# Two terms of a planner: when the logits of the next tile are due, and what the second cut of a top-16 search waits for

## The chip, the cores and the metric

The kernel runs on one core of a Trainium2 chip. Its time is the device time of one execution in microseconds, given as the median of the runs shown. A core has five engines with instruction queues of their own: PE (TensorE, matrix products), DVE (VectorE), ACT (ScalarE), POOL (GpSimd) and SP (SyncE, which here only issues DMAs). Each engine works its queue strictly in order; between engines, and here also between dependent instructions of one engine, semaphores say when a result is there.

## The reference

Eight images of 518 x 518 x 3 are cut into 32 x 32 patches of 16 x 16; with 77 text tokens that gives L = 1101 tokens of 128 values for each. A causal attention of 8 heads follows, and then the part on which this case turns, a sparse attention in which every query keeps its 16 best keys:

```python
xs = jnp.concatenate([x, *_shift4(x)], axis=-1)
y = conv(xs, conv_w, stride 16) + conv_b                  # tokens of the image
h = layernorm(y) @ dense_w + dense_b;  h = concat([h, txt], axis=1)
h = h + attn(_layernorm(h))                               # 8 heads of 64, causal softmax
# ffn(_layernorm(h)): x + depthwise conv over tokens, qkv, 8 heads of 16, then
logits = jnp.einsum('bmd,bpd->bmp', qd * scale, kd)       # 1101 x 1101 for each head
_, idx = lax.top_k(logits, 16)
attn = softmax(einsum(q * scale, k[idx]));  out = einsum(attn, v[idx])
h = h + out @ wo_w.T + wo_b
```

## The kernel before

**Work.** A tile is 128 queries of one head against all 1101 keys. An image has 8 heads x 9 tiles = 72 tiles, the whole kernel 576. While the 72 tiles of image c are searched, the convolution and the causal attention of image c+1 are worked on the same engines; in the last image nothing of that kind is left beside the search.

**One tile.** PE computes the logits into `logit_ps`, three banks of PSUM of which there is one copy (`logits`, L1181, three matmuls). DVE then takes four passes over 1101 columns:

- `first` (L1611): MAX8, the eight largest of `logit_ps`, into `top`
- `strike` (L1618): MATCH_REPLACE8 with its small MATCH_VALUE_LOAD, copies the logits to `A` with these eight struck out. When it is done, `logit_ps` is free, and PE may write the next tile's logits
- `second` (L1623): MAX8, the next eight largest, of `A`
- `cut` (L1631): MATCH_REPLACE8 with its load, writes `M` (two buffers), in which now sixteen are struck

POOL marks the struck places in `M` (`mark`, L986 to L996), a DMA transposes it into `MT` (`turn_m`, issued by SP), and for a batch of four tiles PE makes nine `flip` (logits again, transposed, with the mask added, L1194 and L1199), ACT exponentiates each into `PT` (`weigh`, L1431), and PE sums the values in three `sum_sparse` (L1214) and turns the result back (`back`, L1020). Of the causal attention DVE has the row maxima (`rowmax`, L1572, L1577, L1582) and the inversion of row sums (`invert`, L1596), and for layer norms `stat_...` (L1542, L1543).

**Order.** Nothing decides at run time. `make_plan` lists every event with its engine, an assumed duration, a due time and the events behind which it comes. `Plan.arrange` plays this through with a clock of its own: whenever an engine is free, it takes of the events that are ready the one with the earliest due time. The sequence that comes out is each engine's program. `STEP` is the assumed time for a tile, 6.3. The edges in the plan are only for this ordering; the waits on semaphores are written in `build`, from what the data needs: `logits` n waits for `strike` n-1 (one copy of `logit_ps`), `first` for its logits, `strike` for its `first` and for `cut` n-2 (two copies of `A`), `second` for its `strike`, and `cut` for its `second` and for the transposing DMA of tile n-2. These waits are in both kernels alike.

Of the kernel before, what the change touches and what calls it, by code (L numbers as in the profile page):

```python
# [69 lines left out]
TILES = HF * NT  # L70
# [10 lines left out]
QUARTER = TILES // 4  # L81
# [66 lines left out]
class Plan:  # L148
# [5 lines left out]
    def add(self, engine, us, due, event, *behind, opens=None, closes=None, lag=0.12, long=False):  # L154

        assert event not in self.events, event
        self.events[event] = [engine, us, due, list(behind), opens, closes, lag, long]
# [85 lines left out]
def make_plan():  # L243
    plan = Plan()
    add = plan.add

    def group(event, us, due, evac, evac_us, *behind, evac_engine="ACT", evac_behind=()):

        add("PE", us, due, event, *behind, *evac_behind, opens=event)
        add(evac_engine, evac_us, due + 1.0, evac, event, *evac_behind, closes=event)  # L250

    for c in range(B):
# [5 lines left out]
        for i in range(NPT):  # L258
# [3 lines left out]
            else:  # L262
                n = OTHER.index((c, i)) - X_SLOTS
# [173 lines left out]
        for t in range(TILES):  # L437
            n = c * TILES + t
            def tile(back):
                return ((n - back) // TILES, (n - back) % TILES)  # L440
            due = s0 + t * STEP
            first = due - 2 * STEP
            add("PE", 0.65, first - 10, ("logits", c, t), ("stack", c, t // QUARTER), *([("stack_k", 0)] if n == 0 else []),
                *([("strike", *tile(1))] if n else []))
            prior = []
            if n >= TOPS:
                prior = [("mark", *tile(TOPS))]
            add("DVE", 1.31, first, ("first", c, t), ("logits", c, t), *prior)
            add("DVE", 1.38, first, ("strike", c, t), ("first", c, t), *([("cut", *tile(2))] if n >= 2 else []))
            add("DVE", 1.31, first, ("second", c, t), ("strike", c, t))  # L450
            add("DVE", 1.38, first, ("cut", c, t), ("second", c, t), *([("strike", c, t + 1)] if t + 1 < TILES else []),
                *([("turn_m", *tile(M_SLOTS))] if n >= M_SLOTS else []))
            add("POOL", 2.1, first + 5, ("mark", c, t), ("cut", c, t))
            prior = []
            if n >= MT_SLOTS:
                oc, ot = tile(MT_SLOTS)
                prior = [("flip", oc, ot // BATCH, NT - 1)]
            add("SP", 2.0, first + 6, ("turn_m", c, t), ("mark", c, t), *prior, lag=3.0)
            if t % BATCH == BATCH - 1:
                b = t // BATCH  # L460
                m = c * BATCHES + b
                for k in range(NT):
                    prior = []
                    q = NT * m + k
                    if q >= P_SLOTS:
                        o = q - P_SLOTS
                        prior = [("sum_sparse", o // NT // BATCHES, o // NT % BATCHES, o % NT // 3)]
                    group(("flip", c, b, k), 0.46, due + 0.5 * k, ("weigh", c, b, k), 0.5,
                          *[("turn_m", c, t - g) for g in range(BATCH)],
                          *([("flip", c, b, k - 1)] if k else []), evac_behind=prior)  # L470
                for third in range(3):
                    add("PE", 0.86, due + 3 + 1.5 * third, ("sum_sparse", c, b, third),
                        *([("sum_sparse", c, b, third - 1)] if third else
                          [("keep_v", c, g) for g in range(3)] +
                          ([("back", c, b - 1)] if b else [("back", c - 1, BATCHES - 1)] if c else [])),
                        *[("weigh", c, b, k) for k in range(3 * third, 3 * third + 3)],
                        opens=("sums_s", c, b), closes=(third == 2), long=True)
                add("ACT", 0.27, due + 7, ("stow", c, b), ("sum_sparse", c, b, 2),
                    *([("back", c, b - 1)] if b else [("back", c - 1, BATCHES - 1)] if c else []),
                    closes=("sums_s", c, b))  # L480
                group(("back", c, b), 0.17, due + 9, ("keep_o", c, b), 0.22, ("stow", c, b),
                      evac_behind=[("mix", c - 1)] if c else [])
# [14 lines left out]


PLAN = make_plan()
ORDER = PLAN.arrange()  # L500
NTH = {}
# [1159 lines left out]
```

## Time and profile before

| what | value |
|---|---|
| time, median of 3 runs | 3968.11 us (3966.15 to 3972.39) |
| the profiled execution's own time | 3966.15 us |
| its span, first to last instruction | 3964.3 us |
| mean granted clock of TensorE, share of full speed | 0.949 |
| DVE busy | 3560.9 us, 90% of the span |
| PE busy | 3397.9 us, 86% |
| ACT / POOL busy | 2174.0 / 2085.7 us, 55% / 53% |

The search runs from about 370 us, when the first image's tiles start, to 3933 us. Ahead of it lie the folding of the weights and the first image's attention, behind it the last image's output.

Two things about reading times here. A MAX8 or MATCH_REPLACE8 is shown with 1.29 to 1.31 us, but the next instruction may start before that is over, so the price of a pass is its distance from start to start, not its duration. In the view by stretches each busy time has the number of instructions behind it in brackets; the first of the two stretches shown below is an image in the middle, the second the last image. And a gap is only listed with a releaser where the engine stood idle between the end of one and the start of the next.

### The profile page before, as it was taken

To read this page: it belongs to the slowest core of one execution; us is meant where nothing else is said; L and a number is where in the kernel's file an instruction comes from. 1 tells how busy PE (TensorE), PEld (TensorE's weight loads), DVE (VectorE), ACT (ScalarE), POOL (GpSimd) and SP (SyncE) were. 2 spreads that over 40 slices of the span, in tenths; PEclk is the share of its full clock that TensorE was granted. 3 is DMA by queue.
4 is the path that set the end of the run, shared out by engine and by line. 5 is a ranking of instruction groups with operands and counts; after the bars stand their busy time and mean duration, and the time that the engine had idled before them with its cause. 6 is when DMAs were issued, how large, how long until landed. Compare 5 with 4: busy or idle time off the path is not lost.

```text
span 3964.3 us, 88323 instructions
## 1 busy us (share of the span) xinstructions
PE 3397.9 (86%) x31480; PEld 2164.0 (55%) x31480; DVE 3560.9 (90%) x5059; ACT 2174.0 (55%) x5587; POOL 2085.7 (53%) x4675
## 2 busy tenths in 40 slices
PE   5997998889998998989998999989988798966655
PEld 4666555556556555656555555556655455533333
DVE  3335999989998999989999899999999999989996
ACT  0774665556655666556664666556655566533222
POOL 1444555655556555565556555565555655553332
PEclk8998999999999999999999999999999899978777
DMA  6105432264334443254423542244332432243332
GB/s 93 25 10 92 73 70 51 48 123 77 60 51 92 87 73 56 50 116 71 73 53 69 106 74 54 51 102 79 63 54 44 110 66 49 49 88 75 70 57 51
DMA packets 915186, 273.20 MB, mean 69 GB/s; under 512 B 877425, under 2 KB 892226, under 8 KB 914754
## 3 DMA queue, kind: packets, MB, share of 16 engines
q1 hardware_dynamic: 902352, 263.99, 36.3%
q10 hardware_dynamic: 12402, 3.56, 0.7%
q8 instruction: 257, 4.21, 0.4%
q14 instruction: 175, 1.43, 0.1%
HBM read 78.86 MB, written 18.67 MB: 25 GB/s over the span
## 4 chain that ended last, share of the span: by engine, by line
DVE 45%; issue 21%; PE 18%; POOL 6%; SPq 5%; DMA 3%; ACT 2%; ACTq 0%; DVEq 0%; POOLq 0%
DVE top L1611 12%; DVE A L1618 11%; DVE top L1623 9%; DVE M L1631 6%; PE bank_ps L1020 3%; DVE newmax L1577 3%; DMA MT<-M 2%; SPq L843 2%; PE bank_ps L1137 2%; PE bank_ps L1194 2%; PE score_ps L1109 2%; PE bank_ps L1199 2%; PE bank_ps L1214 1%; POOL M L987 1%; DVE negmax L1572 1%
## 5 line engine op out<-in xcount | busy, mean ns | idle before, releaser
L1431 ACT ACTIVATE PT<-bank_ps 125x512 f32<-125x512 f32 x1296 | 750.4, 601 | 710.8 <-PE bank_ps L1199 708.5
L1611 DVE MAX8 top<-logit_ps 128x8 f32<-128x1101 f32 x576 | 747.3, 1297 | 24.9 <-PE logit_ps L1181 24.7
L1623 DVE MAX8 top<-A 128x8 f32<-128x1101 f32 x576 | 747.7, 1298 | 0.6
L1618 DVE MATCH_REPLACE8 A<-top,logit_ps 128x1101 f32<-128x1101 f32 x576 | 746.0, 1295 | 0.9 <-issue 0.9
L1631 DVE MATCH_REPLACE8 M<-top,A 128x1101 bf16<-128x1101 f32 x576 | 744.2, 1292 | 0.3 <-issue 0.3
L1194 PE MATMUL bank_ps<-stack 128*125 128x512 bf16 (+5 forms) x1728 | 601.9, 363 | 79.0 <-DMA MT<-M 46.4
L986 POOL TENSOR_TENSOR top<-top 128x1 f32<-128x1 f32 x576 | 119.8, 208 | 974.0 <-DVE M L1631 972.8
L987 POOL TENSOR_SCALAR M<-M 128x1000 bf16<-128x1000 bf16 x576 | 593.1, 1030 | 49.9
L1181 PE MATMUL logit_ps<-stack 128*128 128x512 bf16 (+1 forms) x1728 | 386.4, 335 | 230.0 <-DVE A L1618 228.4
L1354 ACT ACTIVATE PB<-score_ps,negmax 128x128 f32<-128x128 f32 (+1 forms) x840 | 494.3, 596 | 132.7 <-DVE negmax L1572 107.7
L1373 ACT COPY PTc<-bank_ps 128x512 f32<-128x512 f32 (+2 forms) x800 | 421.0, 547 | 262.4 <-PE bank_ps L1020 258.7
L1199 PE MATMUL bank_ps<-MT,to_keys 128*125 128x256 bf16 (+7 forms) x2016 | 562.9, 316 | 0.0
L1137 PE MATMUL bank_ps<-PTc,qk 128*64 128x128 f32 x5760 | 479.6, 287 | 2.5 <-ACT PTc L1373 1.0
L1020 PE MATMUL bank_ps<-ident,PB 128*128 128x128 f32 x2816 | 439.3, 283 | 37.7 <-POOL PB L957 24.0
L1109 PE MATMUL score_ps<-qk 64*128 64x512 f32 (+4 forms) x1800 | 420.2, 543 | 46.0 <-ACT PB L1354 43.0
L1194 PEld LDWEIGHTS bank_ps<-stack 128*125 128x125 bf16 (+1 forms) x1728 | 240.7, 141 | 314.1 <-issue 179.5
L1214 PE MATMUL bank_ps<-PT,Vf 125*32 125x128 f32 (+1 forms) x10368 | 373.1, 277 | 41.3 <-ACT PT L1431 40.6
L1137 PEld LDWEIGHTS bank_ps<-PTc,qk 128*64 128x64 f32 x5760 | 302.5, 137 | 186.8 <-issue 151.4
L1020 PEld LDWEIGHTS bank_ps<-ident,PB 128*128 128x128 f32 x2816 | 315.1, 143 | 124.5 <-issue 94.7
L1181 PEld LDWEIGHTS logit_ps<-stack 128*128 128x128 bf16 x1728 | 147.5, 100 | 405.8 <-DVE A L1618 280.0
L957 POOL TENSOR_SCALAR PB<-PB,rinv,fix 128x512 f32<-128x512 f32 x384 | 291.8, 768 | 117.1 <-DVE rinv L1596 117.1
L1214 PEld LDWEIGHTS bank_ps<-PT,Vf 125*32 125x32 f32 (+1 forms) x10368 | 258.6, 109 | 161.8 <-issue 86.7
(153 smaller groups left out, 4802.8 us busy)
## 6 DMA issues: line engine op xcount, KB each, us to landing
stack<-qk_parts SPq DMA_DIRECT2D x504, 72.0 KB, 2.8
X<-in_x SPq DMA_DIRECT2D x232, 60.8 KB
qk_parts<-OT SPq DMA_DIRECT2D x16, 864.0 KB, 5.6
X<-in_x SPq DMA_DIRECT2D x232, 57.0 KB
MT<-M SPq DMA_TRANSPOSE x576, 3.2
Wp<-in_L_attn_W_in SPq DMA_DIRECT2D x96, 64.0 KB, 2.0
out<-H SPq DMA_DIRECT2D x8, 512.0 KB
X<-in_x SPq DMA_DIRECT2D x232, 3.6 KB
```

The source lines that it names most:

```text
L987: nc.gpsimd.tensor_scalar(slot[:, 0:128 * (NT - 1)].rearrange("p (k x) -> p k x", x=128)[:, :, 0:KT], raw[:, 0:whole].rearrange("p (k x) - ...
L1020: last = nc.tensor.transpose(where[0:w, 128 * j:128 * j + 128], src, ident[:, :])
L1137: last = nc.tensor.matmul(where[side, 0:128], Vp[0:rows, k, side], PTc[0:rows, slot, 128 * q:128 * q + 128], start=(k == 0), stop=(k == i))
L1181: last = nc.tensor.matmul(logit_ps[:, c0:c1], stack[:, quarter % STACKS, 0, h % 2, 128 * i:128 * i + 128], stack[:, quarter % STACKS, 1, h ...
L1194: nc.tensor.matmul(where[0:rows, 128 * g0:128 * g1], stack[:, quarter % STACKS, 1, h % 2, KT * k:KT * k + rows], stack[:, quarter % STACKS ...
L1199: last = nc.tensor.matmul(where[0:rows, 128 * a0:128 * a1], to_keys[:, 0:rows], MT[:, slot:slot + a1 - a0, k, :], start=False, stop=a1 == g1)
L1214: last = nc.tensor.matmul(where[32 * g:32 * g + 32, 0:128], Vf_of(rows, k, t // NT), PT[0:rows, slot, 128 * g:128 * g + 128], start=(k == ...
L1431: nc.scalar.activation(PT[0:rows, q % P_SLOTS, :], where[0:rows, :], ACT.Exp).then_inc(free(group), 1)
L1611: nc.vector.max(tops_of(n)[:, 0:8], logit_ps[:, 0:L]).then_inc(top8, 1)
L1618: nc.vector.match_replace(A[:, n % 2, :], tops_of(n)[:, 0:8], logit_ps[:, 0:L], NEG).then_inc(cut8, 1)
L1623: nc.vector.max(tops_of(n)[:, 17:25], A[:, n % 2, :]).then_inc(top16, 1)
L1631: nc.vector.match_replace(raw_of(n), tops_of(n)[:, 17:25], A[:, n % 2, :], NEG).then_inc(cut16, 1)
```

## The change

```diff
             due = s0 + t * STEP
             first = due - 2 * STEP
-            add("PE", 0.65, first - 10, ("logits", c, t), ("stack", c, t // QUARTER), ...
+            add("PE", 0.65, first, ("logits", c, t), ("stack", c, t // QUARTER), ...
                 *([("strike", *tile(1))] if n else []))
...
             add("DVE", 1.31, first, ("second", c, t), ("strike", c, t))
-            add("DVE", 1.38, first, ("cut", c, t), ("second", c, t), *([("strike", c, t + 1)] if t + 1 < TILES else []),
+            add("DVE", 1.38, first, ("cut", c, t), ("second", c, t),
                 *([("turn_m", *tile(M_SLOTS))] if n >= M_SLOTS else []))
```

The logits of a tile are due with its first pass, no longer 10 units earlier, so other work on PE that is due in between goes ahead of them. And `cut` of tile t may be planned as soon as `second` of tile t is done; before, it also had to come behind `strike` of tile t+1. The instructions are the same in kind, size and number; the sequences of all engines are new.

DVE, in the middle of image 3, before (the first MAX of `logit_ps` here is tile 42 of the image; `top`, `A` and `M` are named without their buffers):

```order
L1623 MAX top<-A 128x8
L1596 RECIPROCAL rinv<-sums 128x2
L1611 MAX top<-logit_ps 128x8
L1572 TENSOR_REDUCE negmax<-score_ps 128x2
L1618 MATCH_REPLACE A<-top,logit_ps 128x1101
L1631 MATCH_REPLACE M<-top,A 128x1101
L1623 MAX top<-A 128x8
L1611 MAX top<-logit_ps 128x8
L1577 TENSOR_REDUCE newmax<-score_ps 128x2
L1582 TENSOR_TENSOR negmax<-newmax,negmax 128x2
L1618 MATCH_REPLACE A<-top,logit_ps 128x1101
L1631 MATCH_REPLACE M<-top,A 128x1101
```

The L1631 between L1618 and L1623 is the cut of the tile before. DVE, the same place in the changed kernel (the first MAX of `logit_ps` is tile 41):

```order
L1611 MAX top<-logit_ps 128x8
L1618 MATCH_REPLACE A<-top,logit_ps 128x1101
L1577 TENSOR_REDUCE newmax<-score_ps 128x2
L1582 TENSOR_TENSOR negmax<-newmax,negmax 128x2
L1623 MAX top<-A 128x8
L1631 MATCH_REPLACE M<-top,A 128x1101
L1611 MAX top<-logit_ps 128x8
L1572 TENSOR_REDUCE negmax<-score_ps 128x2
L1618 MATCH_REPLACE A<-top,logit_ps 128x1101
L1596 RECIPROCAL rinv<-sums 128x2
L1623 MAX top<-A 128x8
L1611 MAX top<-logit_ps 128x8
```

The cut now stands behind its own tile's second pass, directly or with the next tile's first pass between. DVE in the last image, before:

```order
L1611 MAX top<-logit_ps 128x8
L1618 MATCH_REPLACE A<-top,logit_ps 128x1101
L1631 MATCH_REPLACE M<-top,A 128x1101
L1623 MAX top<-A 128x8
L1611 MAX top<-logit_ps 128x8
```

and after, at the same tile (32 of the image):

```order
L1611 MAX top<-logit_ps 128x8
L1631 MATCH_REPLACE M<-top,A 128x1101
L1618 MATCH_REPLACE A<-top,logit_ps 128x1101
L1623 MAX top<-A 128x8
L1611 MAX top<-logit_ps 128x8
```

Between a tile's L1618 and the next tile's L1611 now stands one pass (L1623), where two stood. PE in the last image, before, from the fifth flip of a batch on (flip = L1194 and L1199, sum = L1214, logits = L1181):

```order
L1194 MATMUL bank_ps<-stack 125x512
L1199 MATMUL bank_ps<-MT,to_keys 125x256 x2
L1181 MATMUL logit_ps<-stack 128x512 x2
L1181 MATMUL logit_ps<-stack 128x77
L1194 MATMUL bank_ps<-stack 125x512
L1199 MATMUL bank_ps<-MT,to_keys 125x256 x2
L1214 MATMUL bank_ps<-PT,Vf 32x128 x12
L1194 MATMUL bank_ps<-stack 125x512
L1199 MATMUL bank_ps<-MT,to_keys 125x256 x2
```

and after, behind the fifth flip of the same batch:

```order
L1214 MATMUL bank_ps<-PT,Vf 32x128 x12
L1194 MATMUL bank_ps<-stack 125x512
L1199 MATMUL bank_ps<-MT,to_keys 125x256 x2
L1194 MATMUL bank_ps<-stack 125x512
L1199 MATMUL bank_ps<-MT,to_keys 125x256 x2
L1194 MATMUL bank_ps<-stack 125x512
L1199 MATMUL bank_ps<-MT,to_keys 125x256 x2
L1214 MATMUL bank_ps<-PT,Vf 32x128 x12
L1194 MATMUL bank_ps<-stack 101x512
L1199 MATMUL bank_ps<-MT,to_keys 101x256 x2
L1181 MATMUL logit_ps<-stack 128x512 x2
L1181 MATMUL logit_ps<-stack 128x77
```

The logits moved from behind the fifth flip to behind the ninth and two of the sums.

## Rows read from the trace of the kernel before

**Rows 1.** The page: busy time of each engine, and shares of the last chain

```profile
PE 3397.9 (86%) x31480; PEld 2164.0 (55%) x31480; DVE 3560.9 (90%) x5059; ACT 2174.0 (55%) x5587; POOL 2085.7 (53%) x4675
DVE 45%; issue 21%; PE 18%; POOL 6%; SPq 5%; DMA 3%; ACT 2%; ACTq 0%; DVEq 0%; POOLq 0%
```

**Rows 2.** Stretches: length; busy PE, PEld, DVE, ACT, POOL; clock; DMA share; GB/s

```profile
880.00:1360.00 480.00, 438.27 (x4128) 277.98 (x4128) 461.56 (x653) 286.84 (x740) 268.60 (x605) 0.98 0.39 73
...
3560.00:3964.00 404.00, 238.41 (x2191) 142.85 (x2191) 363.75 (x431) 114.32 (x224) 145.05 (x367) 0.75 0.33 63
```

**Rows 3.** Groups of DVE by line: busy, mean ns; idle before, releasers

```profile
L1623 DVE MAX8 top<-A 128x8 f32<-128x1101 f32 x576 | 747.7, 1298 | 0.6
L1611 DVE MAX8 top<-logit_ps 128x8 f32<-128x1101 f32 x576 | 747.3, 1297 | 24.9 <-PE logit_ps L1181 24.7
...
L1572 DVE TENSOR_REDUCE negmax<-score_ps 128x2 f32<-128x1024 f32 (+3 forms) x270 | 279.0, 1033 | 49.6 <-PE score_ps L1114 30.6 <-PE score_ps L1109 18.9
L1577 DVE TENSOR_REDUCE newmax<-score_ps 128x2 f32<-128x256 f32 (+3 forms) x180 | 142.5, 792 | 16.8 <-PE score_ps L1114 12.9 <-PE score_ps L1109 3.4
```

**Rows 4.** Timeline of DVE, last image: start, us, instruction

```profile
3565.24 1.30 DVE L1611 MAX8 top<-logit_ps 128x8 f32<-128x1101 f32 x1
3566.64 0.09 DVE L1618 MATCH_VALUE_LOAD A<-top,logit_ps 128x8 f32 x1
3566.72 1.30 DVE L1618 MATCH_REPLACE8 A<-top,logit_ps 128x1101 f32<-128x1101 f32 x1
3567.93 0.08 DVE L1631 MATCH_VALUE_LOAD M<-top,A 128x8 f32 x1
```

**Rows 5.** Timeline of DVE: a second pass directly behind its strike

```profile
3582.93 1.29 DVE L1618 MATCH_REPLACE8 A<-top,logit_ps 128x1101 f32<-128x1101 f32 x1
3584.26 1.31 DVE L1623 MAX8 top<-A 128x8 f32<-128x1101 f32 x1
```

**Rows 6.** Timeline of DVE: the last tile, a cut directly behind its second pass

```profile
3930.91 1.30 DVE L1623 MAX8 top<-A 128x8 f32<-128x1101 f32 x1
...
3932.30 0.09 DVE L1631 MATCH_VALUE_LOAD M<-top,A 128x8 f32 x1
```

**Rows 7.** Timeline of DVE: a reciprocal between independent and between dependent passes

```profile
2000.69 0.15 DVE L1596 RECIPROCAL rinv<-sums 128x2 f32<-128x2 f32 x1
2000.75 1.29 DVE L1611 MAX8 top<-logit_ps 128x8 f32<-128x1101 f32 x1
...
2817.64 1.30 DVE L1611 MAX8 top<-logit_ps 128x8 f32<-128x1101 f32 x1
2818.86 0.14 DVE L1596 RECIPROCAL rinv<-sums 128x2 f32<-128x2 f32 x1
2819.04 0.09 DVE L1618 MATCH_VALUE_LOAD A<-top,logit_ps 128x8 f32 x1
```

**Rows 8.** Timeline of DVE: the strikes that release the first and the last turn

```profile
371.71 1.29 DVE L1618 MATCH_REPLACE8 A<-top,logit_ps 128x1101 f32<-128x1101 f32 x1
...
3923.24 1.29 DVE L1618 MATCH_REPLACE8 A<-top,logit_ps 128x1101 f32<-128x1101 f32 x1
```

**Rows 9.** Timeline of PE: the first turn's logits; a batch of the last image

```profile
373.06 0.64 PE L1181 MATMUL logit_ps<-stack 128*128 128x512 bf16 x3 [0.17 <-DVE A L1618]
...
3919.42 1.10 PE L1181 MATMUL logit_ps<-stack 128*128 128x512 bf16 x3 [4.53 <-DVE A L1618]
3921.14 0.66 PE L1194 MATMUL bank_ps<-stack 128*125 128x512 bf16 x1 [0.62 <-DMA MT<-M]
...
3925.43 0.80 PE L1181 MATMUL logit_ps<-stack 128*128 128x512 bf16 x3
3926.07 0.40 PE L1194 MATMUL bank_ps<-stack 128*125 128x512 bf16 x1
...
3926.62 0.86 PE L1214 MATMUL bank_ps<-PT,Vf 125*32 125x128 f32 x24
3927.42 0.43 PE L1194 MATMUL bank_ps<-stack 128*125 128x512 bf16 x1
```

## What I predict

> **What bounds the kernel now.** I read the busy times first: DVE is busy for 90% of the span and PE for 86%, and the chain that ended last runs over DVE more than over anything else [rows 1]. A share over the whole span mixes stages, so the stretches come next. In a 480 us stretch of a middle image DVE is busy for 461.56 us, or 96%, and PE for 438.27 us; in the last image DVE still has 363.75 us of work in 404 us while PE has only 238.41 [rows 2]. So DVE sets the pace from about 370 to 3933 us, in both kinds of stage. What the change costs is whatever it adds to the distance from one DVE instruction to the next. The groups of DVE say how little slack is left: `second` never waits, and `first` waits for its logits for 24.7 us in all, 38 times in 576; the row maxima wait for their scores for 49.6 + 16.8 us [rows 3]. The third view is the timeline of DVE, from which the true price of a pass comes.
>
> **The price of a neighbour.** A pass that does not depend on the one in front starts 1.21 us after it (3566.72 to 3567.93), though each is shown with 1.30 us. A strike directly behind its own `first` starts its load 1.40 us after it (3565.24 to 3566.64) [rows 4]. So a dependent neighbour costs 0.19 us that an independent one doesn't. All 188 such pairs of the trace have this distance, 1.33 to 1.41. A `second` directly behind its own strike stands at 1.33 us, 0.12 more [rows 5], in all 17 such pairs. A cut directly behind its own `second` occurs once, 1.39 us, 0.18 more [rows 6]. A small instruction between two dependent ones doesn't help beyond its own step: a reciprocal normally costs 0.06 to 0.07, and with one between `first` and strike the load still comes 1.40 after the `first` [rows 7], so this costs 0.12 over the unheld case; by the same reasoning 0.05 between strike and `second`, and 0.11 between `second` and cut.
>
> The old order kept dependent passes apart: strike t, cut t-1, second t, first t+1. The new order puts second t behind strike t and often cut t behind second t. Counted over the two sequences, directly adjacent pairs go from 188 to 143 (`first`, strike), from 17 to 197 (strike, `second`) and from 1 to 116 (`second`, cut). With only a reciprocal between, they go from 99 to 34, from 16 to 105 and from 0 to 42. The term is -45 x 0.19 - 65 x 0.12 + 180 x 0.12 + 89 x 0.05 + 115 x 0.18 + 42 x 0.11 = -8.6 - 7.8 + 21.6 + 4.5 + 20.7 + 4.6 = **+35 us**. A strike behind the cut that it waits for (13 pairs before, one after) gives 1 us back: **+34 us**. It lies on the engine that sets the end, with no cover except where DVE waits for something else right behind the pair; then the wait shrinks by as much.
>
> The Trainium skill ("VectorE: DVE Perf Modes", section "The DRAIN you can't avoid") has chained vector operations cost the same with a semaphore after each as with one after the last, so that the wait on a neighbour is free. By that rule this term would be 0 and my sum 34 us lower. The 188 pairs at 1.40 against 1.21 us disagree [rows 4], so the measurement decides.
>
> **Logits that come too late, first seven images.** `logit_ps` has one copy, so from the end of strike t until `first` t+1 PE must notice, finish what stands ahead in its queue, and run three matmuls. I call the time from the end of the strike to the end of the logits the turn. The first is 373.70 - 373.00 = 0.70 us, the last 3926.23 - 3924.53 = 1.70 [rows 8, 9]; over all 575 the mean is 1.39, and 40% are over 1.25. Before, two passes (2.5 us) covered the turn nearly everywhere, which is why `first` waits so little. After, 75 tiles of the first seven images have only `second`, or `second` and a reciprocal, as cover, against 9 before. If their turns were drawn from the turns of the trace, the mean excess over 1.25 us is 0.39 us, so 66 x 0.39 = 26 us. The planner puts one cover only where by its own clock the logits are early, which argues for less; the floor is 0. On the other side, the later due time lets other work of PE go ahead of the logits at the tiles that keep two covers as well. Their excess over 2.5 us is 0.12 us on average now, and if it doubled for some 300 tiles that would be 36 us more. I take **+20 us** between ends of 0 and 62, nearest to the one-cover count.
>
> **Last image.** Here the queue of PE can be followed. A tile of the new order takes DVE 1.33 + 1.21 + 1.28 + 1.28 = 5.10 us, cadence of the old one 5.17. Before, PE waits for MT (0.62 us), runs five flips in 3925.43 - 3921.14 = 4.29 us at the lower level of the clock (the stretch is granted 0.75 on average [rows 2], and the same flip takes half as long after the logits), then the logits, then the rest [rows 9]. After, the cut of a batch's last tile ends 1.33 + 1.21 + 1.28 = 3.8 us after its strike, no longer 1.28 + 1.21 + 1.21 + 0.19 + 1.28 + 1.28 = 6.45, so MT has landed and the flips start directly behind logits n, and the next logits stand behind nine flips and two sums. Let S be the end of the strike that releases logits n. Logits until S + 1.16 (3919.42 to 3920.52, 0.06 after the strike), five flips until S + 5.45, four more at 0.55 (3926.07 to 3926.62) and two sums at 0.80 (3926.62 to 3927.42) until S + 9.25, logits n+1 until S + 9.9. The next strike ends at S + 5.10, and DVE, having a `second` and a held cut to do, could start the next `first` at S + 7.8: it waits 2.1 us. Were all matmuls granted full speed, the same sum gives S + 7.9 and a wait of 0.1 us. This happens in 16 of the 18 batches: 2 to 34 us. I take the middle, 1.1 us each, **+18 us**. The 50 other tiles here with one cover have an idle PE and a turn of 0.70 us, under 1.25, and cost nothing.
>
> **What comes back.** PE gives scores and turns an earlier place, so part of the 66 us in which row maxima wait for scores [rows 3] should go, and a slower DVE makes every other engine relatively earlier. I take **-10 us**, between 0 and -35. SP and POOL see the same work; their instructions follow the cuts, and a cut still has two tile steps until its buffer of `M` is needed.
>
> Sum: 34 + 20 + 18 - 10 = +62 us. Against the profiled execution's 3966.15 us (span 3964.3) this is 4028; the median of the runs lies 2 us above that execution, so **4030 us**. The lowest ends together give 34 + 0 + 2 - 35 = +1, the highest 34 + 62 + 34 = +130.
>
> **The rivals.**
> 1. *Only the held pairs cost.* The planner placed one cover where the logits are early, and the full-speed case holds in the last image: 34 + 2 - 10 = +26, some 3994 us. For it: `first` hardly waits now, and the clock granted in a middle image is 0.98 [rows 2]. Against it: the turn exceeds the single cover at 40% of tiles.
> 2. *PE becomes the bound of the logits.* The ends of both logits terms are reached, and nothing comes back: +130, some 4098 us. For it: PE is 91% busy in a middle image. Against it: the planner still makes a `first` wait only where it must.
> 3. *Faster: the scores win.* DVE's waits for scores (66 us) vanish because PE no longer lets the logits jump the queue, while logits stay hidden. It decides from the point where more than 34 us come back: 34 - 66 = -32, some 3936 us. For it: a wait of 66 us is larger than the 24.7 for logits. Against it: most score waits stand behind the chain of maxima, exponentials and scores, which the logits' place hardly touches.
> 4. *No change.* Existing idle time of DVE, 18 us in each 480, absorbs the held pairs wholly: about 3969 us.
> 5. *Dependent neighbours cost nothing extra in the new order.* Then only 20 + 18 - 10 = +28 is left, some 3996 us. Against it stand all the pairs measured above. It is what the Trainium skill's section named above would have.
>
> **How the numbers follow.** The forecast gets 0.58, rival 1 0.17, rival 2 0.12, rival 3 0.05, rival 4 0.06, rival 5 0.02. A measurement of this kernel can tell 0.2%, 8 us, from no change. The forecast and rivals 1, 2 and 5 are slower: 0.89, of which 0.01 at the lower edge goes to the same; same 0.07, faster 0.05. The forecast's own range is 4012 to 4055. The range must hold 0.8: from 3988, which takes in rival 1, to 4080, which takes part of rival 2.
>
> **What would show it.** The load of L1631 should show some 10 us more idle time without a releaser, and L1623 about 6 us in place of 0.6, with the loads of L1618 a little less. The wait of `first` for L1181 should rise from 24.7 us to 60 or so, in the last image at one tile in four with 1 to 2 us each. The stretch of an image in the middle should lengthen by 5 to 8 us and the last by 15 to 20. I would be wrong if independent and dependent neighbours turned out alike in the new order, if `first` waited no more than now, or if the waits for scores fell by more than 30 us.

## The result, and the profile after

The changed kernel takes 4089.0 us (4085.94 to 4089.97, 4 runs) against 3968.11 us (3966.15 to 3972.39, 3 runs) for the kernel before on the same chip: a ratio of 1.0302, with a 95% interval of 1.0281 to 1.0322. It is 121 us slower. A fourth run of the kernel before took 5766.96 us, for a reason that nothing here shows, and is left out. The direction was forecast, the size not: 62 us were, and the range ended at 4080.

Groups of DVE by line, whole span, after (columns as in [rows 3]: busy, mean ns; idle before, releasers):

```profile
L1611 DVE MAX8 top<-logit_ps 128x8 f32<-128x1101 f32 x576 | 749.8, 1302 | 92.5 <-PE logit_ps L1181 90.5
L1623 DVE MAX8 top<-A 128x8 f32<-128x1101 f32 x576 | 749.8, 1302 | 6.7
...
L1572 DVE TENSOR_REDUCE negmax<-score_ps 128x2 f32<-128x1024 f32 (+3 forms) x270 | 279.1, 1034 | 55.6 <-PE score_ps L1114 38.4 <-PE score_ps L1109 16.9
L1577 DVE TENSOR_REDUCE newmax<-score_ps 128x2 f32<-128x256 f32 (+3 forms) x180 | 143.3, 796 | 33.7 <-PE score_ps L1114 27.4 <-PE score_ps L1109 5.9
L1618 DVE MATCH_VALUE_LOAD A<-top,logit_ps 128x8 f32 x576 | 48.6, 84 | 16.5 <-DVE top L1611 0.5
L1631 DVE MATCH_VALUE_LOAD M<-top,A 128x8 f32 x576 | 46.6, 81 | 45.2 <-DMA MT<-M 30.2 <-DVE top L1623 0.8 <-issue 0.2
```

Against [rows 3]: `first` waits for its logits for 90.5 us in place of 24.7, and the row maxima wait 55.6 + 33.7 us in place of 49.6 + 16.8. The marks of held pairs (two dependent instructions side by side) are there too: `second` shows 6.7 us of idle time without a releaser in place of 0.6, and of the 45.2 us before the load of L1631 some 14 have no releaser.

The shares of the last chain in the kernel after, first by engine and then by line, from its page, to be set against [rows 1]:

```profile
PE 35%; DVE 30%; issue 17%; POOL 9%; SPq 4%; ACT 3%; DMA 3%; ACTq 0%; DVEq 0%; POOLq 0%
DVE A L1618 9%; PE bank_ps L1020 6%; DVE M L1631 6%; DVE top L1623 5%; DVE top L1611 5%; PE bank_ps L1137 5%; PE bank_ps L1194 5%; PE score_ps L1109 4%; PE bank_ps L1214 3%; PE bank_ps L1199 3%; POOL PB L957 3%; PE logit_ps L1181 3%; POOL M L987 2%; SPq L843 2%; DVE newmax L1577 2%
```

The same two stretches as in [rows 2], in the kernel after:

```profile
880.00:1360.00 480.00, 429.68 (x4062) 271.89 (x4062) 454.90 (x640) 279.70 (x724) 263.61 (x596) 0.98 0.41 73
...
3560.00:4086.00 526.00, 299.69 (x2772) 180.35 (x2770) 449.85 (x539) 147.81 (x298) 193.13 (x462) 0.75 0.33 64
```

The last chain now runs over PE more than over DVE, and over POOL for 9%. In the middle 480 us DVE is busy for 454.90 us in place of 461.56, while the instructions that fit in fell from 653 to 640: fewer passes go through, and the engine idles more.

To see where the 121 us went I took every distance from one DVE start to the next between the first `first` and the last one (3556.6 us before, 3678.3 after) and split each into a listed gap and the rest. The spans of the two profiled executions, 3964.3 and 4086.0 us, differ by the same 121.7 us:

| us | before | after | difference | forecast |
|---|---|---|---|---|
| the four passes and their loads, without gaps | 2912.0 | 2955.8 | +43.8 | +34 |
| all other DVE work, without gaps | 553.1 | 551.1 | -2.0 | 0 |
| `first` waits for logits, images 1 to 7 | 18.5 | 56.1 | +37.6 | +20 |
| `first` waits for logits, last image | 6.2 | 34.4 | +28.2 | +18 |
| waits for scores, the transposing DMA, row sums, other | 66.8 | 80.9 | +14.1 | -10 |
| sum | 3556.6 | 3678.3 | +121.7 | +62 |

All four forecast terms came out above their forecast; the largest difference, 24 us, is in the last of them. By images, the first seven took 13 us more each and the last 32, where the forecast had 5 to 8 and 15 to 20.

### The profile page after: what moved, and what is told of

Same layout as the page of the kernel before. It is cut to its first block, busy times and chain, and to the rows that moved or that the text cites. A ratio compares the mean times of both kernels' runs of the same rounds, so it can differ in the third digit from the quotient of the medians.

```text
span 4086.0 us, 88294 instructions
## 1 busy us (share of the span) xinstructions
PE 3446.9 (84%) x31480; PEld 2189.8 (54%) x31480; DVE 3587.1 (88%) x5059; ACT 2174.7 (53%) x5587; POOL 2071.6 (51%) x4675
## 4 chain that ended last, share of the span: by engine, by line
PE 35%; DVE 30%; issue 17%; POOL 9%; SPq 4%; ACT 3%; DMA 3%; ACTq 0%; DVEq 0%; POOLq 0%
DVE A L1618 9%; PE bank_ps L1020 6%; DVE M L1631 6%; DVE top L1623 5%; DVE top L1611 5%; PE bank_ps L1137 5%; PE bank_ps L1194 5%; PE score_ps L1109 4%; PE bank_ps L1214 3%; PE bank_ps L1199 3%; POOL PB L957 3%; PE logit_ps L1181 3%; POOL M L987 2%; SPq L843 2%; DVE newmax L1577 2%
## 5 line engine op out<-in xcount | busy, mean ns | idle before, releaser
L1611 DVE MAX8 top<-logit_ps 128x8 f32<-128x1101 f32 x576 | 749.8, 1302 | 92.5 <-PE logit_ps L1181 90.5
L1623 DVE MAX8 top<-A 128x8 f32<-128x1101 f32 x576 | 749.8, 1302 | 6.7
L1618 DVE MATCH_REPLACE8 A<-top,logit_ps 128x1101 f32<-128x1101 f32 x576 | 746.2, 1295 | 0.9 <-issue 0.9
L1631 DVE MATCH_REPLACE8 M<-top,A 128x1101 bf16<-128x1101 f32 x576 | 744.3, 1292 | 0.6 <-issue 0.6
L1194 PE MATMUL bank_ps<-stack 128*125 128x512 bf16 (+5 forms) x1728 | 603.8, 365 | 55.5 <-DMA MT<-M 35.6
L987 POOL TENSOR_SCALAR M<-M 128x1000 bf16<-128x1000 bf16 x576 | 591.8, 1027 | 49.7
L1181 PE MATMUL logit_ps<-stack 128*128 128x512 bf16 (+1 forms) x1728 | 387.8, 336 | 256.2 <-DVE A L1618 254.3
L1199 PE MATMUL bank_ps<-MT,to_keys 128*125 128x256 bf16 (+7 forms) x2016 | 563.8, 317 | 0.0
L1020 PE MATMUL bank_ps<-ident,PB 128*128 128x128 f32 x2816 | 460.7, 293 | 84.5 <-POOL PB L957 71.8
L1109 PE MATMUL score_ps<-qk 64*128 64x512 f32 (+4 forms) x1800 | 432.7, 558 | 71.2 <-ACT PB L1354 70.4
L1137 PE MATMUL bank_ps<-PTc,qk 128*64 128x128 f32 x5760 | 489.1, 289 | 3.5 <-ACT PTc L1373 3.2
L1020 PEld LDWEIGHTS bank_ps<-ident,PB 128*128 128x128 f32 x2816 | 334.6, 149 | 189.2 <-issue 158.3
L1214 PE MATMUL bank_ps<-PT,Vf 125*32 125x128 f32 (+1 forms) x10368 | 374.0, 277 | 33.3 <-ACT PT L1431 32.9
L1194 PEld LDWEIGHTS bank_ps<-stack 128*125 128x125 bf16 (+1 forms) x1728 | 242.1, 142 | 294.2 <-issue 172.4
L1181 PEld LDWEIGHTS logit_ps<-stack 128*128 128x128 bf16 x1728 | 146.4, 100 | 431.1 <-DVE A L1618 303.6
L1214 PEld LDWEIGHTS bank_ps<-PT,Vf 125*32 125x32 f32 (+1 forms) x10368 | 259.6, 110 | 154.2 <-issue 91.1
L957 POOL TENSOR_SCALAR PB<-PB,rinv 128x128 f32<-128x128 f32 (+3 forms) x512 | 265.7, 529 | 143.1 <-DVE rinv L1596 143.1
```

Source lines behind the costliest of these rows:

```text
L987: nc.gpsimd.tensor_scalar(slot[:, 0:128 * (NT - 1)].rearrange("p (k x) -> p k x", x=128)[:, :, 0:KT], raw[:, 0:whole].rearrange("p (k x) - ...
L1020: last = nc.tensor.transpose(where[0:w, 128 * j:128 * j + 128], src, ident[:, :])
L1137: last = nc.tensor.matmul(where[side, 0:128], Vp[0:rows, k, side], PTc[0:rows, slot, 128 * q:128 * q + 128], start=(k == 0), stop=(k == i))
L1181: last = nc.tensor.matmul(logit_ps[:, c0:c1], stack[:, quarter % STACKS, 0, h % 2, 128 * i:128 * i + 128], stack[:, quarter % STACKS, 1, h ...
L1194: nc.tensor.matmul(where[0:rows, 128 * g0:128 * g1], stack[:, quarter % STACKS, 1, h % 2, KT * k:KT * k + rows], stack[:, quarter % STACKS ...
L1199: last = nc.tensor.matmul(where[0:rows, 128 * a0:128 * a1], to_keys[:, 0:rows], MT[:, slot:slot + a1 - a0, k, :], start=False, stop=a1 == g1)
```

## The experiments

**The two edits apart.** Two theories for the late logits: they come late because the cover in front of `first` went (A), or because other work goes ahead of them on PE (B).

```diff
- add("PE", 0.65, first - 10, ("logits", c, t), ...
+ add("PE", 0.65, first, ("logits", c, t), ...
```

> The kernel before with only the due time of the logits moved (first - 10 to first); cut keeps its place behind the next tile's strike, 552 tiles keep two passes between a strike and the next first. Theory A (the logits come late because the cover went, that is, because of the cut's edge): 3970 to 3985 us, first waits for logits 25 to 35 us. Theory B (the logits come late because other work goes ahead of them on PE): 4020 to 4050 us, first waits 60 us or more although two passes cover it.

Measured: 4026.3 us, ratio 1.0134 (1.0119 to 1.0150), +53 us. This is what theory B forecast. 552 tiles keep both covering passes, and yet `first` waits as long as with both edits:

```profile
L1611 DVE MAX8 top<-logit_ps 128x8 f32<-128x1101 f32 x576 | 748.1, 1299 | 92.0 <-PE logit_ps L1181 90.1 <-POOL M L996 0.4
L1623 DVE MAX8 top<-A 128x8 f32<-128x1101 f32 x576 | 748.1, 1299 | 0.4
```

Of the 79 us in the first seven images, 43 sit at the same four tiles of each image (46, 45, 31 and 33). The timeline around tile 46 of the third image in this kernel, first PE, then POOL, then DVE (columns as in [rows 4]):

```profile
1581.34 0.29 PE L1114 MATMUL score_ps<-mask_b,ident_b 128*128 128x128 bf16 x2
1584.05 1.06 PE L1020 MATMUL bank_ps<-ident,PB 128*128 128x128 f32 x8 [2.43 <-POOL PBt L957]
1585.05 0.70 PE L1109 MATMUL score_ps<-qk 64*128 64x256 f32 x4
...
1588.79 0.38 PE L1199 MATMUL bank_ps<-MT,to_keys 128*125 128x256 bf16 x2
1589.22 0.41 PE L1181 MATMUL logit_ps<-stack 128*128 128x512 bf16 x2
...
1583.27 0.64 POOL L957 TENSOR_SCALAR PBt<-PBt,rinv 128x77 f32<-128x77 f32 x2
...
1582.64 1.30 DVE L1618 MATCH_REPLACE8 A<-top,logit_ps 128x1101 f32<-128x1101 f32 x1
...
1589.68 1.31 DVE L1611 MAX8 top<-logit_ps 128x8 f32<-128x1101 f32 x1 [2.60 <-PE logit_ps L1181]
```

The strike ends at 1583.94, the logits start at 1589.22. PE stood 2.43 us at the head of its queue on a transposition whose input POOL was still scaling, until 1583.9, and then had a block of scores, turns and flips to do before it came to the logits. The stall itself ended with the strike; what kept the logits back after that are the 5.2 us of work behind it, which it had held up. Two passes cover 2.5 us; this turn took 5.7.

The other edit alone:

```diff
- add("DVE", 1.38, first, ("cut", c, t), ("second", c, t), *([("strike", c, t + 1)] if t + 1 < TILES else []),
+ add("DVE", 1.38, first, ("cut", c, t), ("second", c, t),
```

> The kernel before with only the edge from the next strike to the cut taken out; the logits stay due 10 units early. Directly adjacent dependent pairs: 109 first-strike, 265 strike-second, 53 second-cut, against 188, 17 and 1 before. Theory A: most of the loss, 4040 to 4080 us, with first waiting 60 to 90 us. Theory B: the held pairs alone, about 3995 to 4010 us, first waiting 25 to 35 us.

Measured: 4057.79 us, ratio 1.0218 (1.0203 to 1.0233), +86 us; `first` waits 88.8 us, and the four passes without gaps take 27 us more than before. So theory A holds for this edit as B does for the other. In the first seven images 37 of the 57 us of waits are at tiles with only one of the four passes as cover; in the first experiment nearly all are at tiles with two. Both are true; 53 and 86 make 139, of which 121 are left when both are made.

**The price of a held pair by itself.**

```diff
+ # DVE's order: strike t, cut t-1, second t  ->  strike t, second t, cut t-1
+ ORDER["DVE"] = held_seconds(ORDER["DVE"])
```

> The kernel before with all engines' orders as they are, but in 238 places of DVE's order 'strike t, cut t-1, second t' becomes 'strike t, second t, cut t-1'. Number, size and cover are unchanged; 238 seconds now stand directly behind their strike. If a dependent neighbour costs 0.12 us: +28 us, 3993 to 4000 us, and the distance strike to second is 1.33 at these places. If the wait on a neighbour costs nothing: 3966 to 3974 us.

Measured: 4029.23 us, ratio 1.0148 (1.0130 to 1.0166), +57 us, twice the forecast. The price itself is as forecast: the 255 `second` directly behind their strike stand at 1.33 us in the median, the least at 1.32, and the distances behind strikes sum to 29.5 us more (238 x 0.12 = 28.6). The other half is gaps: 12 us more for logits, nearly all in the last image, and 12 us more for row sums. Moving a cut 1.3 us back delays its mark, its transposition and the flips that need it, which stand in PE's queue ahead of logits; that is the likely way, but no run separates it from the slower pace of DVE itself. Together, the price on the engine in front and the later cuts brought in about as much again through the queues of the others. Groups of DVE in this kernel, whose lines are 12 higher:

```profile
L1635 DVE MAX8 top<-A 128x8 f32<-128x1101 f32 x576 | 750.4, 1303 | 8.7
L1623 DVE MAX8 top<-logit_ps 128x8 f32<-128x1101 f32 x576 | 749.2, 1301 | 38.6 <-PE logit_ps L1193 36.5 <-POOL M L1008 1.7
```

**The block of flips in the last image.** The edit is made in the changed kernel.

```diff
  # flip k of a batch, in the plan
+ *([("logits", c, t + 4)] if c == B - 1 and k == 5 and t + 4 < TILES else []),
```

> The changed kernel, with one more edge in the plan of the last image: the sixth flip of a batch comes behind the logits that stood behind the ninth. If the waits of the last image come from the block of nine flips and two sums: 4060 to 4066 us, 23 to 29 us less than the changed kernel, first waiting 5 us or less in the last image in place of 34. If they come from the single cover itself: within 8 us of 4089.

Measured: 4055.99 us, ratio 1.0215 (1.0189 to 1.0241) against 1.0302 for the changed kernel. Waits of DVE in the last image, after and in this kernel (us, times, longest):

```profile
DVE top L1611 <- PE logit_ps L1181: 34.4, 18, 3.9
```

```profile
DVE top L1612 <- PE logit_ps L1182: 11.3, 8, 4.1
```

The block it is: 23 of the 28 us of added waits go with it, though more tiles have one pass as cover than before the edit (66 in place of 51). The forecast of 5 us or less was still too low: 9 of the 11 us that stay are at the first seven tiles of the image. The time of the last image's tiles falls by 29 us, more than the waits do, since the planner also arranged DVE's last image anew, with 31 fewer directly adjacent dependent pairs, and the passes take 5 us less. Ahead of the last image the orders are the same; the four runs lie between 4048.42 and 4068.10.

**The place of the logits in PE's queue, alone.** In the next three only PE's order is touched: logits move ahead of what the planner had put between the end of their strike and them.

```diff
+ ORDER["PE"] = hoisted(ORDER["PE"])    # every other engine's order stays
```

> The kernel of the first experiment (only the due time moved), its order on DVE, ACT, POOL and SP as it is; in PE's order 208 logits move ahead of what the planner had put between the end of their strike and them (1.7 us of planned work each). Theory 'place in PE's queue' (work ahead of the logits, and the waits that this work runs into, make the first pass late): most of the loss of that kernel goes, 3970 to 3990 us, first waits 30 us or less. Rival 'the planned work itself was shifted' (DVE's new order waits for scores and logits whatever PE does first): 4015 to 4030 us.

Measured: 4020.26 us, ratio 1.0127 (1.0102 to 1.0153). The time is the rival's. `first` now waits 16 us in place of 90, as the theory had it, and next to nothing is won. Waits of DVE in this kernel, whose lines are 19 higher:

```profile
DVE negmax L1591 <- PE score_ps L1133: 80.3, 49, 5.8
DVE M L1650 <- DMA MT<-M: 53.3, 27, 4.1
DVE rinv L1615 <- ACT PB L1373: 41.7, 45, 2.3
```

The same wait before these moves, of `negmax` for L1114, was 37.1 us. All listed gaps of DVE in the stretch of the search are 92 us in the kernel before, 169 in the first experiment and 170 here: only the name changed. So what was late was not the logits as such but PE's work against DVE's order; the equal sums say this, though no run sets the old order of DVE against this order of PE. Whichever item stood last in the queue bore the label.

> The changed kernel with 278 logits moved ahead in PE's order in the same way (2.0 us of planned work each), all other orders as they are. Place in PE's queue: 4040 to 4055 us, the waits of first fall from 90 to 40 us or less, while the held pairs stay. Rival: within 8 us of 4089.

Measured: 4066.4 us, ratio 1.0251 (1.0228 to 1.0273). Waits of `first` fell from 90.5 to 31 us, those for scores rose by 22 and for row sums by 12: of 59 us taken off, 23 arrive in the time, which lies between the two expectations.

> The kernel before with 189 logits moved ahead in PE's order (1.1 us each). If the queue is what makes first wait for its 25 us: 3955 to 3965 us. If the work that now comes later (scores, turns) is waited for instead: 3970 to 3990 us.

Measured: 3966.4 us, ratio 0.9994 (0.9984 to 1.0004), no change, again between the two expectations; `first` waits 5 us in place of 25, and waits for the transposing DMA and others take it up.

**A planner that knows the price of a held pair.**

```diff
- self.later[f] = max(..., now + us + (lag if events[f][0] != g or lag > 1 else 0.06))
+ self.later[f] = max(..., now + us + (lag if events[f][0] != g or lag > 1 else 0.19))
```

> The kernel before, but the planner's clock counts 0.19 us between an instruction and the next one on its engine that depends on it, in place of 0.06. Directly adjacent pairs on DVE fall only from 206 to 192. If held pairs are the only thing that this touches: 3960 to 3972 us. A planner whose clock is nearer to the chip could also place the logits better: 3945 to 3960 us.

Measured: 4008.36 us, ratio 1.0103 (1.0081 to 1.0124), slower by 41 us, outside both expectations. The passes without gaps take what they did (2912.9 us). The first `first` starts 14 us later, and the waits for scores are 47 us in place of 10. What in the new order makes the scores late is open. So a new order can cost this much with fewer held pairs, which raised the question whether the order before is simply a lucky one.

**By degrees, or luck.** The due time of the logits in steps, the edge in place.

> The kernel before with the logits due 5 units ahead of their first pass in place of 10; the edge of the cut stays. Theory 'later logits cost by degrees': between the kernel before (10 units, 3967) and the first experiment (0 units, 4026), so 3985 to 4005 us. Rival 'any new order costs, whatever the value' (the order before is a lucky one): 10 to 60 us above before here and also at 8, 12 and 20 units, with no trend.

> Logits due 8 units ahead. By degrees: 3967 to 3985 us. Lucky order: 3980 to 4030 us. Directly adjacent dependent pairs on DVE: 253 against 206 before, nearly all of them first-strike, which at 0.19 us adds 9 us.

> Logits due 12 units ahead. By degrees: 3960 to 3980 us, with 270 adjacent pairs against 206 (12 us of the time). Lucky order: 3980 to 4030 us.

> Logits due 20 units ahead, 198 adjacent pairs. By degrees: 3945 to 3965 us, faster than before. Lucky order: 3980 to 4030 us.

| logits due ahead of `first` by | ratio to before, 95% interval | `first` waits, us | directly adjacent pairs |
|---|---|---|---|
| 0 (first experiment) | 1.0134 (1.0119 to 1.0150) | 90 | 135 |
| 5 | 1.0071 (1.0052 to 1.0091) | 56 | 198 |
| 8 | 0.9995 (0.9985 to 1.0004) | 34 | 253 |
| 10 (before) | 1 | 25 | 206 |
| 12 | 0.9983 (0.9973 to 0.9993) | 23 | 270 |
| 20 | 0.9936 (0.9915 to 0.9957) | 19 | 198 |
| 40 | 1.0033 (1.0018 to 1.0048) | 20 | 283 |

By degrees. Each step earlier is as fast or faster up to 20, within the intervals, and at 20 units (3944.27 us) the kernel is 0.6% faster than the one before (0.4 to 0.9%). The times at 5 and 12 units lie in the ranges forecast by degrees, those at 8 and 20 less than 1 us below theirs. At 12 units the pairs, 64 more and nearly all `first` and strike, add 12 us to the passes without gaps where 64 x 0.19 gives 12.2.

**What stays open after that.** Whether early logits make up for the lost cover, and whether the trend turns.

> The cut's edge taken out, the logits due 20 units ahead: DVE has 387 directly adjacent dependent pairs against 198 of the kernel with the edge at 20 units, and 396 tiles with one large pass as cover. If the edge costs by itself what it does at 10 units (the step from before to the edge-only kernel, 88 us): 4025 to 4040 us against that kernel's 3944. If the early logits make up for the lost cover and only the held pairs stay (about 25 us): 3965 to 3980 us.

Measured: 3990.35 us, ratio 1.0047 (1.0032 to 1.0061): between the expectations. Against the kernel at 20 units with the edge, the edge costs 46 us here (44 by the ratios, since the two were measured on different chips), where it costs 86 at 10 units. The passes without gaps take 16 us more and `first` waits 27 us more in the last image, the block of flips again; in the first seven images it waits only 14 us more, where the edge at 10 units added 39, although 396 tiles of the kernel have one large pass as cover. Other waits fall by 14 us. So early logits make up for most of the lost cover in those images, and not behind the block of flips.

> The edge kept, logits due 40 units ahead. If earlier is always better: 3930 to 3944 us. If the gain ends where the logits already go first and the other work of PE then comes late: 3944 to 3970 us, with the waits for scores above the 9 us of the kernel at 20 units; its 283 adjacent pairs against 198 add 15 us.

Measured: 3983.83 us, ratio 1.0033 (1.0018 to 1.0048). The trend turns, and further than either expectation had it. `first` waits as at 20 units, the waits for scores are 23 us in place of 9 and for the transposing DMA 51 in place of 40, and the passes without gaps take 15 us more, as its pairs have it.

## Why the prediction was wrong, by its own steps

**What bounds the kernel** was right: DVE sets the pace, and the 121.7 us of its ledger are the difference of the spans.

**The price of a neighbour** was right in kind and near in size. In the new order `second` stands 1.33 us behind its strike and the strike 1.41 behind its `first`, as medians of 197 and 142 pairs, and the swap alone and the order at 12 units give 29.5 for 28.6 and 12 for 12.2. In the changed kernel the passes without gaps take 43.8 us more, where 34 were forecast; part of the excess is how I split, since a listed gap counts only from the shown end of the instruction in front, and with each new wait, 62 of them of `first`, the 0.09 us by which neighbours normally overlap is booked to what stands in front. A cut directly behind its `second`, in the trace before once, was placed rightly. The sentence of the Trainium skill ("VectorE: DVE Perf Modes", section "The DRAIN you can't avoid") that a semaphore between chained operations costs nothing extra, measured there on eight copies, does not hold here: the swap changed nothing on DVE but which neighbour is waited for, and its distances rose by what the price said. Rival 5 rested on that sentence. The new order can be read from the timeline of DVE in the kernel after, tile 34 of the last image and the next `first`:

```profile
3838.86 0.07 DVE L1631 MATCH_VALUE_LOAD M<-top,A 128x8 f32 x1
3838.92 1.29 DVE L1631 MATCH_REPLACE8 M<-top,A 128x1101 bf16<-128x1101 f32 x1
3840.13 0.08 DVE L1618 MATCH_VALUE_LOAD A<-top,logit_ps 128x8 f32 x1
3840.20 1.29 DVE L1618 MATCH_REPLACE8 A<-top,logit_ps 128x1101 f32<-128x1101 f32 x1
3841.53 1.31 DVE L1623 MAX8 top<-A 128x8 f32<-128x1101 f32 x1
3842.94 0.09 DVE L1631 MATCH_VALUE_LOAD M<-top,A 128x8 f32 x1
3843.02 1.29 DVE L1631 MATCH_REPLACE8 M<-top,A 128x1101 bf16<-128x1101 f32 x1
3845.30 1.31 DVE L1611 MAX8 top<-logit_ps 128x8 f32<-128x1101 f32 x1 [0.99 <-PE logit_ps L1181]
```

Strike to `second` 1.33, `second` to the load of its cut 1.41, independent neighbours 1.20 to 1.21.

**Logits in the first seven images** is one of the two steps that failed. It read +20 with +62 as its upper end and measured +37.6, and the waits are not where it had them. I drew the new turns from the turns of the old trace and multiplied by the lost covers, 75 tiles. Those 75 tiles wait 6.4 us in all, in 8 waits, where the draw gave some 26: the planner puts one cover where the logits are early, which I had named and then not followed. The other 49.7 us of the 56.1 stand at all the other tiles, 37.4 of them at 284 tiles that keep two of the four passes as cover; of this kind 482 tiles waited 16.8 us before. This was the part that I had put at an upper end and taken as nothing. The turn is itself made by the order of PE, and the change made that order anew: its mean went from 1.39 to 2.02 us after, and to 1.64 with the due time alone. The first experiment shows the size of it: 53 us from the due time with the covers in place. The late placing does not add the duration of one neighbour; it puts the logits behind work that itself waits. In the first seven images PE waits 64 us for DMAs in that kernel in place of 30, and for POOL and ACT as before (164 us, before 160); with both edits the waits for POOL and ACT are 224 us.

**The last image** was right in mechanism and small in size, +28.2 us for +18. Followed, one batch was to wait 0.1 to 2.1 us. PE in the same batch of the kernel after:

```profile
3836.45 1.10 PE L1181 MATMUL logit_ps<-stack 128*128 128x512 bf16 x3 [4.00 <-DVE A L1618]
3837.35 0.67 PE L1194 MATMUL bank_ps<-stack 128*125 128x512 bf16 x1
...
3842.79 0.43 PE L1194 MATMUL bank_ps<-stack 128*125 128x512 bf16 x1 [0.25 <-ACT PT L1431]
...
3844.16 0.42 PE L1194 MATMUL bank_ps<-stack 128*101 128x512 bf16 x1
3844.41 0.38 PE L1199 MATMUL bank_ps<-MT,to_keys 128*101 128x256 bf16 x2
3844.63 0.63 PE L1181 MATMUL logit_ps<-stack 128*128 128x512 bf16 x3
```

The strike that releases the first of these logits ends at S = 3836.39. The forecast put the next `first` ready to go at S + 7.8, which is what the distances above give (cut's pass from 3843.02, so 3844.23), and the logits' end between S + 7.9 and S + 9.9; it was 3845.26, S + 8.9, since only the first two flips ran at the lower level of the clock (0.86 us each from start to start, the third 0.46). The wait here is 0.99 us. Fifteen batches wait in this way, up to 2.4 us, 1.7 in the mean where I took 1.1 for 16; together 25.9 us. Three waits at the first seven tiles of the image make the other 8.5. The 51 tiles with one cover have one wait among them, 1.9 us, as forecast nearly nothing.

**What comes back** is the other step that failed, and the larger miss: -10 us forecast, +14.1 measured. I reasoned that scores would gain the place the logits gave up, and that part of the 66 us of waits for them would go. But only some 10 of those 66 us lie in the search; the rest lie ahead of 370 us, in the first image's attention, where no logits were in the way of the scores. In the search the waits for scores rose from 9.8 to 30.2 us. Rival 3 counted on the same 66 us. Two of PE's waits in the kernel after, whole span (us, times, longest), for what POOL and ACT make of the row maxima:

```profile
PE bank_ps L1020 <- POOL PB L957: 71.8, 48, 3.3
PE score_ps L1109 <- ACT PB L1354: 70.4, 83, 2.0
```

Before they were 24.0 and 43.0 us, so of 142 us 75 are new. With the due time alone the two come to 54 us, with the edge alone to 108: the new ones come with the edge. Why POOL and ACT are later there was not tried by a run of its own.

**The rivals.** Rival 2, PE as the bound of the logits, gave 4098 us and came nearest, but not by its own sum: its +130 let nothing come back and took the highest ends of both logits terms, where in fact three terms were each above their middle and one had the wrong sign. It had a chance of 0.12, and the range stopped short of it. The four terms were treated as if they could miss independently; the swap experiment speaks against it, since a delay of DVE by 28.6 us, together with the later cuts, came with 24 us of new waits.

What is not settled is why moving the logits back to the front of PE's queue won only 6 us of the 53. The trace shows that the waits went over to scores and row sums; which of the other engines' orders would have to be taken back as well was not tried.

## What to carry to other kernels

Where in-order queues of several engines feed each other, the turn-round of a resource in the old trace is no property of the resource but of the order, so don't price a new order with the old distribution of waits: here it gave 26 us where 6 stood and left out 35 elsewhere. Durations carried over well. Let the range reach to the sum of all upper ends, because misses can go together, as they did here. Before counting on a wait to go away, look in which stage it lies; a sum over the whole span doesn't say. When a priority moves, ask what the item will stand behind that itself waits. Try a priority in steps before taking it for tuned: here it was worth 0.6% between 10 and 20 units, and lost it again at 40.

## What the runs showed of the hardware

A MAX8 or MATCH_REPLACE8 over 1101 fp32 columns costs 1.21 us from start to start if its neighbour is independent, 1.33 (MAX8 on what MATCH_REPLACE8 wrote) or 1.40 (the load of MATCH_REPLACE8 on what MAX8 wrote) if not, in all 188 pairs of `first` and strike before, in all 255 of strike and `second` in the swapped kernel, and in 115 of the 116 of `second` and cut after. A reciprocal between the two doesn't help: after, 105 pairs of strike and `second` with one between stand at 1.32 to 1.34 all the same. I had not expected how evenly this price adds up (12 us for 64 pairs), nor that a 2.43 us stall of PE for POOL would show on DVE, the engine that sets the end, only as a wait of 2.60 us for something else.
